# Small operations between GpSimd's scatters, and a later place for one deviation

## The edit

In the lone tiles and for the second group's first eight rows, GpSimd runs a power operation on two columns ahead of every second scatter, rows and results counted together; its result is read by nobody. The third group's deviation moves from ahead of the loop to tile 2 of it, ahead of that tile's rows; within a tile, the deviation now comes before the rows for the fourth group too.

```diff
--- before.py
+++ after.py
@@ -102,7 +102,7 @@
              3: (22, (2, 1, 2, 1, 2, 2, 1, 2, 2, 1))}
 PLAN_AT = {1: 3, 2: 13, 3: 25, 4: 31}
 REST_AT = {0: 0, 1: 7, 2: 15, 3: 29}
-EACH = 2
+EACH, TOGETHER = 2, 2
 HALF = ROWS // 2
 ROUTE_STEPS, PLAN_STEPS, REST_STEPS = 20, 16, 6
 
@@ -188,7 +188,7 @@
         first_key = sb("first_key", [P, E], F32)
         region = sb("region", [P, E], F32)
         keep_sum = sb("keep_sum", [P, E, GT + 1], F32)
-        half_power = sb("half_power", [P, GT], F32)
+        half_power, unread = sb("half_power", [P, GT], F32), sb("unread", [P, 2], F32)
         pad_row = sb("pad_row", [P, ROW], F32)
         PW = UW + E
         proj_hi, proj_lo = sb("proj_hi", [P, UW], F32R), sb("proj_lo", [P, UW], F32R)
@@ -279,7 +279,7 @@
         gap_done, turn_w_done, weight_done = sem("gap_done"), sem("turn_w_done"), sem("weight_done")
         prefix_done, pos_ready, idx_done = sem("prefix_done"), sem("pos_ready"), sem("idx_done")
         carry_done, count_ready, count_seen = sem("carry_done"), sem("count_ready"), sem("count_seen")
-        ids_done, row_done = sem("ids_done"), sem("row_done")
+        ids_done, row_done, paused = sem("ids_done"), sem("row_done"), sem("paused")
 
         sent = [[sem(f"sent{q}_{half}") for half in range(2)] for q in range(NG)]
         planning, planned, pad_out = sem("planning"), sem("planned"), sem("pad_out")
@@ -528,6 +528,15 @@
                         out_offset=bass.IndirectOffsetOnAxis(ap=row[:, k, D:ROW].bitcast(U32), axis=0),
                         in_=y[:, t % YB], in_offset=None,
                         bounds_check=DUMP - 1, oob_is_err=False).then_inc(y_out[k], 16)
+
+            pauses = [0]
+
+            def pause():
+
+                if pauses[0]:
+                    pool.wait_ge(paused, pauses[0])
+                pool.tensor_tensor(unread[:], half_power[:, 0:2], half_power[:, 0:2], ALU.pow).then_inc(paused, 1)
+                pauses[0] += 1
 
             inverse_deviation(0)
             pool.memset(ones_bf[:], 1.0).then_inc(filled, 1)
@@ -555,23 +564,35 @@
             row_ids(0, 0)
             row_ids(0, 1)
             inverse_deviation(1)
-            for q in range(2):
-                if q:
-                    row_ids(q, 0)
-                for n in range(HALF if q else ROWS):
-                    scatter_row(q, n)
-            inverse_deviation(2)
+            for n in range(ROWS):
+                scatter_row(0, n)
+            row_ids(1, 0)
+            for n in range(HALF):
+                if n % TOGETHER == 0:
+                    pause()
+                scatter_row(1, n)
+            went = [0]
+
+            def paced():
+
+                if went[0] % TOGETHER == 0:
+                    pause()
+                went[0] += 1
+
             for j in range(J + 1):
                 for t in range(TILE[j], TILE[j] + UNITS[j]) if j < J else ():
+                    for q, at in STATS_AT.items():
+                        if t == at + 2:
+                            inverse_deviation(q)
                     for q in ROWS_SENT:
                         for n in share(ROWS_SENT, q, t):
                             if n % HALF == 0:
                                 row_ids(q, n // HALF)
+                            paced()
                             scatter_row(q, n)
-                    for q, at in STATS_AT.items():
-                        if t == at + 2 and q > 2:
-                            inverse_deviation(q)
                 for d in sent_down(j) if j < J else (J - 2, J - 1):
+                    if j < FIRST_PAIR:
+                        paced()
                     scatter_result(d)
 
             pool.wait_ge(pair_in[POOL_ADDS], 32)
```

## The computation

```python
xn = _layernorm(x, axis=-1)
...
gate = jax.nn.sigmoid(h @ W_gate + b_gate)
return gate * h                       # s; h is a complex decaying scan of xn over time, two scales
...
logits = jnp.einsum('btd,de->bte', X, Wg) + bg
topv, topi = jax.lax.top_k(logits, S)
w = jax.nn.softmax(topv, axis=-1)
xs = X[:, :, None, :] * w[..., None]
out = X
for e in range(E):
    h = jax.nn.silu(jnp.einsum('btsd,dh->btsh', xs, W1[e])) * jnp.einsum('btsd,dh->btsh', xs, W3[e])
    y = jnp.einsum('btsh,hd->btsd', h, W2[e])
    mask = (topi == e)[..., None]
    out = out + jnp.where(mask, y, 0.0).sum(axis=2)
...
g = _silu(_L0_ffn_ref(xn, ...))
x = x + s * g
```

## Baseline

| | before |
|---|---|
| median of 3 runs | 320.31 us (320.03 to 320.79) |
| the profiled execution | 319.23 us, its span 317.5 us |
| granted TensorE clock, mean | 0.977 of full speed |
| PE busy | 289.1 us (91%) |
| DVE busy | 228.3 us (72%) |
| ACT busy | 170.8 us (54%) |
| POOL (GpSimd) busy | 149.2 us (47%) |
| chain of waits that ended last | PE 69%, DVE 15%, ACT 7%, issue 6% |
| POOL: result scatters, 71 | 69.4 us, 977 ns each |
| POOL: row scatters, 64 | 68.6 us, 1072 ns each |
| POOL: deviations, 4 | 6.7 us, 1665 ns each |

### Its profile

The page is one execution under the profiler, slowest core; times in us unless marked ns, Lnnn a source line. Parts: engine busy times, 40 slices in busy tenths (PEclk is TensorE's granted clock), DMA queues, the critical chain, the costliest instruction groups (busy, mean ns, idle before and its releaser), DMA issues.

```text
span 317.5 us, 6515 instructions
## 1 busy us (share of the span) xinstructions
PE 289.1 (91%) x1972; PEld 255.0 (80%) x1972; DVE 228.3 (72%) x594; ACT 170.8 (54%) x361; POOL 149.2 (47%) x172
## 2 busy tenths in 40 slices
PE   8964776899999999999999999999999999997983
PEld 8854734799987989989999888899999999796431
DVE  3888894798498895787885785776776867564086
ACT  2889545667256784466745744555454554442031
POOL 2448878576214556466766743234243343434010
PEclk9976699999999999999999999999999999999999
DMA  6959634114410151102328539759687834940696
GB/s 178 352 192 337 186 108 101 45 51 120 123 43 17 36 149 62 35 33 61 102 66 153 168 119 352 253 195 317 252 283 248 294 119 134 343 138 13 211 384 199
DMA packets 42797, 52.17 MB, mean 164 GB/s; under 512 B 5622, under 2 KB 33530, under 8 KB 40844
## 3 DMA queue, kind: packets, MB, share of 16 engines
q1 hardware_dynamic: 36428, 40.57, 40.8%
q0 software_dynamic: 4320, 8.43, 7.8%
q10 hardware_dynamic: 2016, 2.76, 2.5%
HBM read 22.20 MB, written 14.26 MB: 115 GB/s over the span
## 4 chain that ended last, share of the span: by engine, by line
PE 69%; DVE 15%; ACT 7%; issue 6%; DMA 1%; POOL 1%; POOLq 0%; SPq 0%; DVEq 0%
PE bank L1449 12%; PE bank L1393 6%; PE bank L1394 5%; PE bank L1395 5%; PE bank L1402 5%; PE bank L1433 5%; PE bank L1450 5%; PE bank L1404 4%; PE bank L1403 4%; PE bank L1495 3%; PE bank L1187 2%; ACT rows L649 2%; PE bank L1188 2%; PE bank L1189 2%; PE bank L1369 2%
## 5 line engine op out<-in xcount | busy, mean ns | idle before, releaser
L526 POOL DMA_INDIRECT y_dram<-stage,row x71 | 69.4, 977 | 106.6 <-DVE stage L1122 95.4
L517 POOL DMA_INDIRECT rows_dram<-rows,slot_row x64 | 68.6, 1072 | 25.4 <-issue 15.6
L710 ACT ACTIVATE stage<-bank 128x512 f32<-128x512 f32 x71 | 42.5, 598 | 70.5 <-PE bank L1395 40.7
L1449 PE MATMUL bank<-ew,hid_t 128*128 x284 | 73.2, 340 | 1.3 <-DVE stage L1122 0.7
L1449 PEld LDWEIGHTS bank<-ew,hid_t 128*128 128x128 f32 x284 | 53.6, 189 | 1.8 <-issue 1.6
L723 ACT ACTIVATE hid_t<-bank 128x512 fp32r<-128x512 f32 x71 | 40.8, 599 | 10.3 <-PE bank L1433 7.9
L1106 DVE TENSOR_TENSOR stage<-bank,stage 128x512 f32<-128x512 f32 x41 | 28.2, 689 | 20.0 <-PE bank L1395 19.5
L1393 PE MATMUL bank<-ew,row_t_hi 128*128 x82 | 34.7, 423 | 3.6 <-DVE row_t_lo L1100 3.4
L1450 PE MATMUL bank<-ew,hid_t 128*128 x164 | 36.5, 223 | 0.0
L1106 DVE TENSOR_TENSOR bank<-bank,stage 128x512 f32<-128x512 f32 x30 | 21.0, 700 | 18.6 <-PE bank L1404 18.6
L1394 PE MATMUL bank<-ew,row_t_lo 128*128 x82 | 32.4, 395 | 0.0
(11 more groups left out here) (175 smaller groups left out, 688.0 us busy)
## 6 DMA issues: line engine op xcount, KB each, us to landing
u<-ew SPq DMA_DIRECT2D x10, 1024.0 KB, 4.9
mix<-ew SPq DMA_DIRECT2D x5, 1024.0 KB, 5.6
stage<-in_L_ffn_W SPq DMA_DIRECT2D x15, 256.0 KB, 5.1
early<-in_L_attn_x SPq DMA_DIRECT2D x7, 512.0 KB, 4.8
row<-rows_dram SPq DMA_DIRECT2D x41, 64.5 KB, 2.0
xn_dram<-early SPq DMA_DIRECT2D x4, 512.0 KB, 4.3
u<-xn_dram SPq DMA_DIRECT2D x4, 512.0 KB
ew<-y_dram SPq DMA_DIRECT2D x8, 256.0 KB, 6.9
```

Of the source, the lines that this page charges most:

```text
L517: pool.indirect_dma_start(out=rows_dram[:, :], out_offset=bass.IndirectOffsetOnAxis(ap=slot_row[:, q % 2, at:at + 1], axis=0), in_=rows[:, ...
L526: pool.indirect_dma_start(out=y_dram[:, :], out_offset=bass.IndirectOffsetOnAxis(ap=row[:, k, D:ROW].bitcast(U32), axis=0), in_=y[:, t % Y ...
L710: act.activation(silu[:, t % 2], bank[:], ACT.Silu).then_inc(silu_done, 1)
L1449: pe.matmul(to, hi[:, at:at + P], w[c], start=(c == 0), stop=False, skip_group_check=True)
```

## Forecast, written ahead of the run

TensorE was taken as the limit, busy 44.94 of 45 us from 145 to 190 us, so only a new wait could move the end. 320.3 + 1.8 us of late row scatter gave 322.1 us, range 320.2 to 325.0.

## Timing with the edit

Run time went up by 2.4%.

The changed kernel takes 328.24 us (327.47 to 328.49, 8 runs), the kernel before beside it 320.45 us (320.03 to 320.93, 8 runs): a ratio of 1.0241, 95% interval 1.0230 to 1.0253. The forecast was 322.1 us with a range up to 325.0 us: the side was right, but of the 7.8 us lost it had 1.8 us, under a quarter.

What follows compares the result with a forecast made beforehand.

Steps and rivals of the forecast that it cites:

- the opening of the pairs: First pair's row load waits for the fourth group's last row scatter; no slack, delay reaches the end one for one, 1.8 us.
- the openings at tile 9 and 25: Openings of the second and third phases: about ten us in hand for the second, some five for the third.
- the moved deviation: Third group's deviation, after three more row scatters: ends near 67 us, about one us before VectorE takes it up; given nothing.
- the price of a pause: GpSimd's two-column power operation: a quarter of 1.67 us for eight columns plus a fixed part, estimated at 0.5 us.
- the sum: Pauses ahead of five scatters, 173.5 to 184.39 us: 2.5 us less 0.7 us spare, 1.8 us added to 320.3 us.
- The rival of a disturbance: Rival in the early-pauses run: every pause slows other engines or transfers alike, 2.5 us, 323 us; no chance given.
- The prediction's way to a faster kernel: Pauses fit scatter gaps, spaced transfers land sooner, TensorE's 0.3 us wait goes, waits before 60 us shrink: 319.7 us; faster 0.13.

## Review

### Why the side was right and the size wrong

**The main cause.** GpSimd works in program order, and the pauses, 0.75 us of a power operation each, push its scatters back until the last row scatter of the fourth token group starts at 192.09 us in place of 184.39 us. The load of the first pair's rows waits for it. TensorE's matmuls, which before went on there without a wait, wait 7.5 us for that load (its weight load 7.9 us in place of 0.3 us); during that wait its clock falls. With the same 40 pauses as fills of 0.13 us the kernel took 319.05 us, with none 319.0 us, with all of them as power operations 328.24 us. So neither their number nor their semaphore nor the moved deviation costs: only their time on GpSimd does.

**Right: where it would hurt.** The prediction said that there was no slack between that row scatter and TensorE's transposes at the opening of the pairs, and that a delay would go on one for one. The scatter came 7.7 us later, the transposes 8.05 us. It also said that the openings at tile 9 and 25 would hold, and that the moved deviation is free: TensorE waited for no other row load, and the moved deviation alone gave 319.0 us beside 320.51 us. With all pauses the third group's deviation ends at 68.24 us, and VectorE takes it up at 69.18 us. One reading was off without harm: the opening at tile 9 was said to have about ten us in hand. From the last row scatter of its group (77.67 us) to the transposes (88.69 us) are 11.0 us before, less the 5.3 us from scatter to transposes at the opening of the pairs, so 5.7 us.

**Wrong: the price of a pause.** It was set at 0.5 us, a quarter of the 1.67 us for eight columns plus a fixed part. The bar of two columns is 0.68 to 0.80 us in 39 of 40 pauses. Eight columns less two are 0.9 us for six, 0.15 us a column, so by estimate some 0.45 us of it do not depend on the columns; the sum had left 0.1 us for them. Net of the shorter gap and the longer scatter behind it, a pause adds 0.71 us. With that, the same sum would have given 5 x 0.71 - 0.7 = 2.8 us in place of 1.8 us.

**Wrong, and the larger step: only the last five pauses were counted.** The sum began at 173.5 us as if GpSimd were up to date there. In the kernel after it never is. This result scatter is the last for which it stands idle, after:

```profile
137.60 1.00 POOL L526 DMA_INDIRECT y_dram<-stage,row  x1 [1.80 <-DVE stage L1143]
```

From there on no gap between its instructions is over 0.31 us, the gap that stands between any two scatters, and 17 pauses lie between that scatter and the one at 192.09 us. They add 17 x 0.71 = 12.1 us. The same stretch before begins at 136.64 us, the first row below; behind it come nine longer gaps (in brackets), less 0.30 us each together 5.35 us to spare:

```profile
136.64 0.98 POOL L526 DMA_INDIRECT y_dram<-stage,row  x1 [3.60 <-DVE stage L1122]
...
147.40 0.98 POOL L526 DMA_INDIRECT y_dram<-stage,row  x1 [0.86 <-DVE stage L1122]
...
149.32 1.01 POOL L517 DMA_INDIRECT rows_dram<-rows,slot_row  x1 [0.77 <-issue]
...
155.06 0.98 POOL L526 DMA_INDIRECT y_dram<-stage,row  x1 [0.92 <-DVE stage L1122]
...
159.35 0.98 POOL L526 DMA_INDIRECT y_dram<-stage,row  x1 [0.78 <-DVE stage L1122]
...
162.89 0.98 POOL L526 DMA_INDIRECT y_dram<-stage,row  x1 [1.29 <-DVE stage L1122]
...
167.52 0.98 POOL L526 DMA_INDIRECT y_dram<-stage,row  x1 [1.12 <-DVE stage L1122]
...
172.22 0.98 POOL L526 DMA_INDIRECT y_dram<-stage,row  x1 [1.00 <-DVE stage L1122]
...
175.09 0.98 POOL L526 DMA_INDIRECT y_dram<-stage,row  x1 [0.63 <-issue]
...
179.28 0.98 POOL L526 DMA_INDIRECT y_dram<-stage,row  x1 [0.68 <-issue]
```

That leaves 6.7 us, and with the 0.96 us by which the stretch began later (137.60 against 136.64 us) it makes the 7.7 us seen. Two runs show the backlog: with only the 13 pauses of tiles 12 to 21 the kernel took 318.88 us, since the spare time behind them made up for them; with only the five counted pauses it took 323.21 us, with a wait of 2.7 us. Neither set costs what the 27 pauses from tile 12 on cost together, 328.31 us: 13 of them cost nothing by themselves, yet they use up the spare time that the others would need. That last step comes from the sum; no run had only the pauses from tile 22 on.

**Missing: what a wait does to the clock.** TensorE's granted clock is 1.00 up to 192 us, 0.83 in the stretch from 192 to 196 us in which it does nothing, and 0.50, its level of 1.2 GHz, from 196 to 200 us, in which it starts to work again at 197.73 us. The two pairs of tiles behind it take 13.35 us in place of 11.84 us: 1.5 us that no term of the sum held. With five pauses and a wait of 2.7 us it was still 1.2 us. The Trainium skill, page "TensorE: Matmul & The Clock Gate", section "What's actually happening", says that the throttled state is the default and that activity lifts it. The trace agrees: after the idle stretch the clock was 0.50, and with TensorE at work it was back at 1.00 from 204 us on.

**The rival of a disturbance** does not explain the loss. Were the pauses a load on what the engines share, all of them would cost. The 13 pauses up to tile 11 cost nothing (318.7 us), nor do the next 13 (318.88 us), and VectorE's large operations keep their times: the product for the hidden tile takes 689 ns before and after, the low part of the turned one 684 ns, the sum of a result 487 ns. The Trainium skill, page "GPSIMD Engine Reference", section "8. Key points", says that GpSimd shares its SBUF interfaces with VectorE and contends with its instructions in a 2-port mode or with two SBUF inputs. Those three rows cannot speak to that, since each has at most one SBUF input. The trace agrees at one place, the first pause, where GpSimd is the one that is held up:

```profile
46.50 2.44 POOL L538 TENSOR_TENSOR unread<-half_power 128x2 f32<-128x2 f32 x1
```

It takes 2.44 us, and 2.45 us in the kernel with pauses only up to tile 11, where every other pause takes 0.68 to 0.80 us; what it has too much, 1.7 us, is about the time of the VectorE operation with two SBUF inputs that runs beside it, 128x1536, from 46.62 to 48.36 us. In the kernel before, the row scatter at 47.33 us beside the same operation took 1.94 us in place of 0.96 us. That it comes first is not the reason: where the first pause stands at 105.07 us, in the kernel with those of tiles 12 to 21 alone, it takes 0.75 us. It costs nothing at the end, as this pause is among the free ones.

**Open.** The kernels in which TensorE did not wait for the row load ran at 318.7 to 319.05 us, 1.2 to 1.8 us under the kernel before beside them, at intervals that end just under or at 1. The early fall of the clock is not the reason: among executions with a mean clock of 0.976 to 0.978 the kernel before took 319.30 to 319.78 us and the one with pauses up to tile 11 beside it 317.76 to 318.64 us. The move of the deviation is the one thing that they all have. The prediction's way to a faster kernel put such a gain on TensorE's waits before 60 us, but it lies later: from tile 18's transpose to tile 33's TensorE took 59.7 us in the trace of before and 59.1 us in each of the seven with the deviation moved, without a wait that would explain it. How the move would give that was not found.

### What to carry to other kernels

An operation added to an engine that works in order is not priced by the few instructions ahead of the deadline: go back to the last point at which the engine stood idle for want of data, add up every insertion from there, and subtract the idle time above the fixed gaps. An engine that is 47% busy over the span can have no slack in one stretch, and a transfer that the bounding engine already waits 0.3 us for is the sign that it hasn't. Where a wait of some us falls on TensorE, add the time at the lower clock to it.

### What the runs showed of the hardware

- A power operation on GpSimd has a large fixed part: 1.67 us for 128x8, 0.68 to 0.80 us for 128x2, by estimate from these two sizes some 0.45 us that do not depend on the columns.
- A VectorE operation with two SBUF inputs can hold GpSimd up: the one pause that ran beside such an operation of 1.74 us took 2.44 us. A fill, which reads nothing, took 0.12 us at the same place. Beside smaller ones, of 0.15 to 0.41 us, no pause took over 0.80 us.
- The 0.30 us gap between two indirect DMAs of GpSimd is partly free: a fill of 0.09 to 0.15 us in it leaves the distance of the scatters at 1.29 us, against 1.27 us without.
- TensorE's clock fell behind a wait of 2.7 us as it did behind one of 7.5 us, and cost nearly as much, 1.2 against 1.5 us. The clock also fell near 52 us in some profiled executions and not in others: from 53 to 54 us it was granted 0.50 after the change and 1.00 before. One with pauses only up to tile 11 shows 1.00, one with no pause 0.50, so this is not tied to the pauses; with it tile 1 came up to 1.5 us later, and by tile 33 half of that or more was made up.
